# First attention of a two-layer language model tower: q and k from one-hot features and token tables, no v projection, a first phase for statistics

**Profile.** The page is one execution under the profiler, slowest core; times in us unless marked ns, Lnnn a source line. Parts: engine busy times, 40 slices in busy tenths (PEclk is TensorE's granted clock), DMA queues, the critical chain, the costliest instruction groups (busy, mean ns, idle before and its releaser), DMA issues. The chain is left out here.

```text
span 4122.1 us, 70706 instructions
## 1 busy us (share of the span) xinstructions
PE 3480.5 (84%) x19484; PEld 2358.1 (57%) x19549; DVE 2647.5 (64%) x7190; ACT 1821.5 (44%) x5749; POOL 1250.2 (30%) x1903
## 2 busy tenths in 40 slices
PE   5999999999999999998798989699975676676676
PEld 2666666666666666665576666366643455455454
DVE  4777777777777777774576766433334566566564
ACT  2555555555555555554343343133323443444443
POOL 3434343434343434341132323200003232232230
PEclk9999999999999999998799999799985666676676
DMA  1000000000000000000100000122224443443442
GB/s 56 3 2 3 2 2 3 2 3 2 3 2 3 2 3 2 3 1 23 66 30 22 31 26 33 61 86 88 87 69 91 93 99 90 95 100 86 97 98 55
DMA packets 208166, 166.80 MB, mean 40 GB/s; under 512 B 16059, under 2 KB 198098, under 8 KB 207570
## 3 DMA queue, kind: packets, MB, share of 16 engines
q1 hardware_dynamic: 195218, 130.73, 12.9%
q0 software_dynamic: 12864, 35.14, 2.8%
HBM read 86.92 MB, written 78.91 MB: 40 GB/s over the span
## 5 line engine op out<-in xcount | busy, mean ns | idle before, releaser
L315 PE MATMUL bank<-wqkv,xt 128*128 128x512 f32 x1536 | 746.6, 609 | 28.2 <-DVE t L597 27.7
L459 ACT ACTIVATE probs<-bank,nbias,qscale 128x128 f32<-128x128 f32 x1024 | 456.9, 471 | 173.6 <-DVE nbias L619 173.6
L262 POOL TENSOR_TENSOR rsh<-rtmp,neghalf 128x8 f32<-128x8 f32 x256 | 419.2, 1638 | 20.1
L315 PEld LDWEIGHTS bank<-wqkv,xt 128*128 128x128 f32 x1536 | 263.0, 191 | 235.0 <-issue 186.6
L617 DVE TENSOR_REDUCE smax<-bank 128x4 f32<-128x512 f32 x256 | 176.3, 689 | 288.3 <-PE bank L343 275.0
L1862 ACT ACTIVATE c_probs<-c_sc,c_nbias 128x128 f32<-128x128 f32 x512 | 197.4, 387 | 322.6 <-DVE c_nbias L1995 322.6
L261 POOL TENSOR_TENSOR rtmp<-ssq,eps 128x8 f32<-128x8 f32 x256 | 73.6, 288 | 794.8 <-DVE ssq L590 768.8
L366 PE MATMUL bank<-vbuf,probs_t 128*128 128x64 f32 x2048 | 258.9, 280 | 2.3
L366 PEld LDWEIGHTS bank<-vbuf,probs_t 128*128 128x128 f32 x2048 | 241.5, 194 | 24.8 <-DVE obuf L628 16.5
L1406 PE MATMUL bank<-b_w,b_nx 128*128 x544 | 246.6, 596 | 0.0
L395 PE MATMUL bank<-wo,ot 128*128 128x256 f32 x1024 | 236.1, 384 | 0.3 <-ACT ot L477 0.2
(11 more groups left out here) (309 smaller groups left out, 7456.7 us busy)
## 6 DMA issues: line engine op xcount, KB each, us to landing
scratch<-c_posb SPq DMA_DIRECT2D x32, 1032.0 KB, 8.4
c_shifted<-scratch SPq DMA_DIRECT2D x64, 512.0 KB, 4.8
b_x<-sorted_x SPq DMA_DIRECT2D x136, 128.0 KB, 2.1
sorted_y<-b_nx SPq DMA_DIRECT2D x136, 128.0 KB, 1.7
out<-c_res SPq DMA_DIRECT2D x32, 256.0 KB, 6.1
idm<-in_idm SPq DMA_DIRECT2D x64, 64.0 KB, 2.5
b_w<-in_l_ew SPq DMA_DIRECT2D x1, 4096.0 KB, 13.7
wqkv<-in_wqkv_t SPq DMA_DIRECT2D x1, 3072.0 KB
```

The lines of the kernel that those rows point to most:

```text
L262: g.tensor_tensor(out=rsh[:, c], in0=rtmp[:, 0:8], in1=neghalf[:, 0:8], op=ALU.pow).then_inc(rs_ready, 1)
L315: ins = t.matmul(bank[c % 2][:], xt[:, half, d], wqkv[:, d, c * BANK:(c + 1) * BANK], start=(d == 0), stop=(d == DC - 1))
L459: ins = a.activation(probs[:, g % 2, j], bank[4 + g % 2][:, j * TOK:(j + 1) * TOK], ACT.Exp, bias=nbias[:, g % 2, j:j + 1], scale=qscale[: ...
```

**Timings so far.**

| what | value |
|---|---|
| median of 3 runs | 4141.68 us |
| profiled execution, span | 4122.1 us |
| TensorE busy | 3480.5 us, 84% |
| VectorE, ScalarE, GpSimd busy | 2647.5, 1821.5, 1250.2 us |
| first matmul's wait for the weights | 22.2 us |
| first attention | from there to about 1925 us |

**Computes.**

```python
# embedding: V = 28
token_embeds = emb[input_ids]
pca_feat = _sliding_window_features(pca_lookup[input_ids], mask)     # mean over a window of 3
cont = pca_feat @ proj_w + proj_b
fused = concatenate([token_embeds, cont], -1) @ fus_w + fus_b
h = layernorm(fused) * ln_g + ln_b
# first attention: B, T, C = 64, 128, 256; H, D = 16, 64
x = layernorm(h)
q, k, v = split(einsum('btc,oc->bto', x, wqkv), 3, -1)               # to heads
q = _rope(_rmsnorm(q, q_norm_w), cos, sin)
k = _rope(_rmsnorm(k, k_norm_w), cos, sin)
attn = einsum('bhtd,bhsd->bhts', q, k) * D ** (-0.5)                  # causal, softmax
...
h = h + einsum('bte,ce->btc', out, wo)
```

**Modification.** The embedded row of a token is a linear function of a 64-wide feature row: a one-hot of the token (28 columns), a windowed weight over the tokens (28), and constants. So q and k are this row, scaled by the inverse deviations of the two norms, times a 64-row table made once from weights. A first phase builds features for all sequences, gets both variances as quadratic forms, writes the hidden rows and keeps the scaled features, plain and transposed, in SBUF. The attention weights multiply the feature rows instead of v, a column of ones gives the sum of the softmax, and one table of 1024 rows (v weights times output weights) replaces the output weights. Each step gets its features by SBUF-to-SBUF transfers. The two halves of a step's heads now share one set of PSUM banks over a pipeline of three stages, the query's scale is left to the exponential as before, and GpSimd does the sums of the rotation.

First phase (after the token tables are made):

```diff
+        def features(n):            # VectorE, 16 sequences each, 4 times
+            cur, win = x0[:, sl, 0:VOCAB], x0[:, sl, WIN:WIN + VOCAB]
+            turn(v.tensor_tensor(cur, *hot(1), ALU.is_equal))
+            v.tensor_tensor(win, cur, weight(1), ALU.mult)
+            for k in (0, 2):
+                turn(v.tensor_tensor(seen[:], *hot(k), ALU.is_equal))
+                turn(v.tensor_tensor(seen[:], seen[:], weight(k), ALU.mult))
+                ins = v.tensor_tensor(win, win, seen[:], ALU.add)
...
+        def quadratic(n):           # 4 sequences each, 16 times
+            turn(v.tensor_tensor(prod[:].rearrange("p (q i v) -> p q i v", i=2, v=64), b[:].rearrange("p (q i v) -> p q i v", i=2, v=64),
+                                 x, ALU.mult))
+            wait(dve, r_ready, 2 * n)
+            v.tensor_reduce(quad[:], prod[:].rearrange("p (q i v) -> p q i v", i=2, v=64), AX_X, ALU.add).then_inc(var_done, 1)
+        def second_variance(n):
+            dve.wait_ge(r_ready, 2 * n + 1)
+            turn(v.tensor_tensor(var2[:], quad[:, :, 1], cross, ALU.subtract))
+            turn(v.tensor_tensor(var2[:], var2[:], r1[:, n % 2], ALU.mult))
+            turn(v.scalar_tensor_tensor(var2[:], cross, 2.0, var2[:], ALU.mult, ALU.add))
+            turn(v.tensor_tensor(var2[:], var2[:], r1[:, n % 2], ALU.mult))
+            v.tensor_tensor(var2[:], var2[:], const, ALU.add).then_inc(var_done, 1)
+        def hidden_rows(n):
+            for q in range(4):
+                ins = v.scalar_tensor_tensor(h[:, (4 * n + q) * D:(4 * n + q + 1) * D], b[:, (q % 2) * D:(q % 2 + 1) * D],
+                                             r1[:, n % 2, q:q + 1], shift[:], ALU.mult, ALU.add)
+        for it in range(1, PGROUPS + 2):
+            if it - 1 < PGROUPS: quadratic(it - 1)
+            if it >= 2:
+                scale_features(it - 2)
+                hidden_rows(it - 2)
+            if it - 1 < PGROUPS: second_variance(it - 1)
...
+            turn(g.tensor_tensor(out=ptmp[:], in0=quad[:, :, 0], in1=eps5[:, 0:4], op=ALU.add))      # GpSimd, twice a group
+            g.tensor_tensor(out=r1[:, n % 2], in0=ptmp[:], in1=neghalf[:, 0:4], op=ALU.pow).then_inc(r_ready, 1)
```

The step on TensorE, ScalarE and VectorE:

```diff
-            for d in range(DC):
-                ins = t.matmul(bank[c % 2][:], xt[:, half, d], wqkv[:, d, c * BANK:(c + 1) * BANK],
-                               start=(d == 0), stop=(d == DC - 1))
+        def qk_proj(s, half, j, u):
+            wait(pe, rope_read, 4 * s + 2 * u)
+            for i in range(2):
+                rows = slice(64 * i, 64 * i + 64)
+                t.matmul(bank[i][:], xst_b[rows, half], tw[rows, u * BANK:(u + 1) * BANK], start=True, stop=True,
+                         skip_group_check=True).then_inc(qk_filled, 1)
...
+            q, a, b = it, it - 1, it - 2
+            if A: scores(a, 0)
+            if B:
+                p_transposes(b, 2)
+                values(b, half, None, 2)
+                p_transposes(b, 3)
+                values(b, half, None, 3)
+                o_transposes(b, 0)
+            if Q: qk_proj(q, half, j, 0)
+            if B:
+                o_transposes(b, 1)
+                out_proj(b)
+            if A:
+                qk_transposes(a, 1, 0)
+                qk_transposes(a, 1, 1)
+                p_transposes(a, 0)
+                values(a, other, j - 1 + half, 0)
+                p_transposes(a, 1)
+                values(a, other, None, 1)
+                scores(a, 1)
+            if Q:
+                qk_proj(q, half, j, 1)
+                qk_transposes(q, 0, 0)
+                qk_transposes(q, 0, 1)
...
-                ins = a.activation(probs[:, g % 2, j], bank[4 + g % 2][:, j * TOK:(j + 1) * TOK], ACT.Exp,
-                                   bias=nbias[:, g % 2, j:j + 1], scale=qscale[:, half, hd:hd + 1],
-                                   accum_out=psums[:, half, hd:hd + 1])
+                ins = a.activation(probs[:, g, j * TOK:(j + 1) * TOK], bank[4 + g % 2][:, j * TOK:(j + 1) * TOK], ACT.Exp,
+                                   bias=nbias[:, g % 2, j:j + 1], scale=qscale[:, half, g // 2, hd:hd + 1])
...
+            if B:
+                pt_copy(b, 2)
+                pt_copy(b, 3)
+            if A: exps(a_, other, 0)
+            if B: ot_copy(b, 0)
+            if A: exps(a_, other, 1)
+            if B: ot_copy(b, 1)
+            if Q:
+                square(q, 0, 0)
+                square(q, 0, 1)
             if A:
+                qkt_copy(a_, 1, 0)
+                qkt_copy(a_, 1, 1)
+                pt_copy(a_, 0)
+                pt_copy(a_, 1)
+            if Q:
+                square(q, 1, 0)
+                square(q, 1, 1)
+            if A: exps(a_, other, 2)
+            if Q:
+                qkt_copy(q, 0, 0)
+                qkt_copy(q, 0, 1)
+            if A: exps(a_, other, 3)
...
+            if A:
+                row_max(a, other, 0)
+                row_max(a, other, 1)
+                rope(a, 1, 0)
+            if B: o_norm(b, 1)
+            if A: rope(a, 1, 1)
+            if Q: rope(q, 0, 0)
+            if A: k_scale(a, 1)
+            if B: residual(b)
+            if Q: rope(q, 0, 1)
+            if A: o_norm(a, 0)
+            if Q: k_scale(q, 0)
+            if A:
+                row_max(a, other, 2)
+                row_max(a, other, 3)
```

More of the change, by code:

```diff
@@ L112, in program, with __init__, __call__ @@
             second_attention(ctx, block, shared, local, done, out)
+VROW = 28
+WIN = 32
+ONE = 29
+PGROUPS = SEQS // 4
+class Turn:
+    def __init__(self, eng, sem):
+        self.eng, self.sem, self.n = eng, sem, 0
+    def __call__(self, ins):
+        self.n += 1
+        ins.then_inc(self.sem, 1)
+        self.eng.wait_ge(self.sem, self.n)
 def first_attention(ctx, block, shared, local):
@@ new lines, in first_attention @@
+    mean1 = sb("mean1", [64, 1])
+    is_v, not_v = sb("is_v", [64, 1]), sb("not_v", [64, 1])
+    t0t = sb("t0t", [P, DC, 64])
+    t2t = sb("t2t", [P, DC, P])
+    idm = sb("idm", [SEQS, 2, TOK], I32)
+    idf, maskf = sb("idf", [SEQS, TOK + 2]), sb("maskf", [SEQS, TOK + 2])
+    msum = sb("msum", [SEQS, TOK])
+    winw = sb("winw", [SEQS, 3, TOK])
+    idw = sb("idw", [P, 6, SEQS])
+    x0 = sb("x0", [P, SEQS, 64])
+    seen = sb("seen", [P, 16, VOCAB])
+    xst = sb("xst", [64, SEQS * TOK])
@@ new lines, in first_attention @@
+    negmax, nbias = sb("negmax", [P, 2, 4]), sb("nbias", [P, 2, 4])
+    pinv = sb("pinv", [P, 2, 8])
+    big, small = wqkv[:].rearrange("p c n -> p (c n)"), wo[:].rearrange("p c n -> p (c n)")
+    roped, qkt, probs = (big[:, i * 4 * BANK:(i + 1) * 4 * BANK].rearrange("p (a b) -> p a b", a=4) for i in range(3))
+    probs_t, obuf = small[:, 0:2 * BANK].rearrange("p (a b) -> p a b", a=2), small[:, 2 * BANK:4 * BANK]
+    ot = sb("ot", [P, AH * AD // P, TOK])
+    xt0 = ot[0:64].rearrange("p a b -> p (a b)").rearrange("p (a b) -> p a b", a=2)
@@ L194, in first_attention @@
+    xst_in, xs_in = [sem(f"a_xst_in{i}") for i in range(2)], [sem(f"a_xs_in{i}") for i in range(2)]
+    qk_filled, sq_done, ssq_done, rs_ready = (sem(n) for n in ("a_qk", "a_sq", "a_ssq", "a_rs"))
+    rope_read, summed, k_done = sem("a_rope_read"), sem("a_summed"), sem("a_k")
     qkt_filled, qkt_evac = sem("a_qkt_filled"), sem("a_qkt_evac")
@@ L243, in hot_mean @@
[L243 to L262, removed]
-        def body(it, j, half, live):
[L265 to L276, removed]
+        pool.wait_ge(s_const, 8)
@@ new lines, in _, with head_rsqrt @@
+        for it in range(PGROUPS):
+            first_rsqrt(it)
+            second_rsqrt(it)
+        def head_rsqrt(s, half, u, i):
+            n = 4 * s + 2 * u + i
+            pool.wait_ge(ssq_done, n + 1)
+            wait(pool, rs_ready, n)
+            g.tensor_tensor(out=rtmp[:], in0=ssq[:, 2 * u + i], in1=(eps6 if i else eps64)[:, 0:8], op=ALU.add).then_inc(rtmp_done, 1)
+            pool.wait_ge(rtmp_done, n + 1)
+            if i:
+                wait(pool, k_done, 2 * (s - 1) + u + 1)
+                g.tensor_tensor(out=rsh[:, u], in0=rtmp[:], in1=neghalf[:, 0:8], op=ALU.pow).then_inc(rs_ready, 1)
+            else:
+                wait(pool, exp_done, 4 * (s - 2) + 2 * u + 2)
+                g.tensor_tensor(out=qscale[:, half, u], in0=rtmp[:], in1=neghalf[:, 0:8], op=ALU.pow).then_inc(rs_ready, 1)
@@ new lines, in rope_sum @@
+        def rope_sum(s, u, i):
+            pool.wait_ge(rope_read, 4 * s + 2 * u + i + 1)
+            if i == 0:
+                wait(pool, qkt_filled, 4 * (s - 1) + 2 * u + 1)
+                dst = roped[:, 2 * u]
+            else:
+                dst = y1[:, 1]
+            g.tensor_tensor(out=dst, in0=y1[:, i], in1=y2[:, i], op=ALU.add).then_inc(summed, 1)
+        def body(it, j, half, live):
+            if live(1):
+                for i in range(2):
+                    head_rsqrt(it - 1, 1 - half, 1, i)
+                    rope_sum(it - 1, 1, i)
@@ L277, in body @@
             if live(0):
```

(242 more changed lines are left out.)

426 lines of the change are left out of this document (143 added, 283 removed).

**Outcome.** Slower: a run takes 11.5% more time than it did.

The changed kernel takes 4617.02 us (median of 4 runs, 4613.43 to 4627.82) against 4139.31 us (4 runs). The ratio is 1.1153, 95% interval 1.1132 to 1.1173: 478 us more.

A forecast was written before the change was run, and what follows sets the result against it. TensorE was taken to bound the kernel before, a serial loop of about 28 us the new step. 4142 + 100 us at a 28.3 us step, moved by some clock loss to a step near 29.3, gave 4300 us, range 4080 to 4540.

The forecast's parts named there:

- TensorE bounds the step before: First attention of the kernel before: TensorE, busy 888 of 960 us at clock 1.00, bounds a step of about 28.6 us.
- Two thirds of the projection go, and its pairs overlap: Projection, 740 us busy before: two thirds of its records go; pairs left lie in separate row halves and may overlap.
- The new order is a serial loop of about 28 us, so the step hardly gets shorter: New step of the first attention: four head groups in series, 9.6 us, plus other work, about 28 us in all.
- the terms of the loop: New step: head groups 9.6 us, output projection 3.7, scores 1.7, projections 1.2, transposes 1.1, and waits of 3.5, 2.5, 3.5.
- 3.5 us for rotation and normalisation: New step, ahead of the first projection: about 3.5 us with TensorE idle.
- 2.5 for the transposes of the output and their hand-over: New step: 2.5 us for o_transposes, hand-over and copies.
- The clock: New step: TensorE busy about 70%, clock 0.70 as seen before at 68%; its half of the loop stretches up to 4 us.
- The first phase, 160 us at 5.5 us a group: New serial start: features, 16 groups at about 5.5 us each, then tables; 160 us where 26 stood, less one pipeline step.
- Sum: Whole kernel: 4142 + 100 us at a 28.3 us step; with some clock loss, a step near 29.3 and 4300 us.
- the strongest way to the other side: New step: hand-overs overlap more, the clock holds, step falls to 24 us, time to 3960 us; chance of faster 0.27.

**Why the prediction had the right side and missed the size.**

The kernel became 478 us slower. The main cause is TensorE's lost clock: the new step (one sequence of the first attention) has two long waits of TensorE, 4.0 us for exponentials and 2.2 us for rotation and normalisation, and from the first of them to its next dense stretch TensorE ran at a granted clock of 0.50 of full speed. With 13 matmuls of no use put into the two waits, the clock was 0.98 and the time 4227.3 us instead of 4617.0: 390 us. The rest, 90 us (100 by the two profiles), is the new first phase (163 us more until the first finished sequence) less a step that at full clock is a little shorter than the old one (28.36 against 29.28 us, 58 us over 63 steps).

- *TensorE bounds the step before, since it is busy 888 of 960 us.* Not borne out as it stands. With half of the old projection left out (12 of 24 records) TensorE's busy time fell by 4.6 us a step, and the step by 0.75, from 29.28 to 28.53 (one run); with 1.1 us less busy time on VectorE it fell by 0.14. So neither engine alone sets the step. A loop of about 28.5 us through several engines, right behind TensorE's 27 us, fits both runs; which operations close it is not shown. A busy share of 93% does not say what the engine's work is worth: half of the projection was worth 48 us in all. The old step was also read too short, as 28.6 us, and entered the sum as 28.3; by the additions that end each sequence it is 29.28.
- *Two thirds of the projection go, and its pairs overlap.* Held: 8 records a step instead of 24, and four records of 512 columns in the two row halves took 1.03 us, where four over all 128 rows took 1.88 before. The Trainium skill, "TensorEngine Tiling (Array Packing)", section "Theoretical Speedup", allows up to twice the speed at 64 rows; this trace agrees.
- *The new order is a serial loop of about 28 us, so the step hardly gets shorter.* The conclusion held: 28.36 us with the clock restored. That the order binds shows in the reordering: with both transposes of a pair ahead of both values, the same instructions took 29.70 us a step instead of 34.52, and the kernel 4306.4 us. By an estimate from TensorE's busy time about half of that came by the clock, which rose too, from 0.71 to 0.79; at a clock near 1.00 the reordering was worth at least 1.8 us (26.55 us a step at 0.95, with the first wait filled, against 28.36 at 0.98 in the given order with both filled). But the terms of the loop do not add up to 28: as listed they come to 30.8 us with each pair counted twice, or 26.8 counted once. Two of them were too large: 3.5 us for rotation and normalisation and 2.5 for the transposes of the output and their hand-over took 3.5 together with both waits filled. That 28 came out is in part luck.
- *The clock.* This is the step that failed, in its price. The sum took only about 1 us a step for the lost clock, with up to 4 as the worst. It cost 6.16 us (34.52 less 28.36). The half clock lies on the very stretch where TensorE's work is the loop: scores 2.08 us for 1.16, values 1.96 for 1.10, a projection 2.08 for 1.03. The Trainium skill, "TensorE: Matmul & The Clock Gate", section "HAM oscillation — how this bites in real kernels", tells the same of another kernel: idle gaps between bursts send the array back to half rate, and every next burst starts cold. The trace agrees: 4.00 us of waiting, then 0.50. The mean clock of 0.70 was read off another stretch of the kernel before, by its busy share, and it is what the changed steps show (0.70 to 0.71). That is luck as well: at 80% busy the clock was 1.00 in the old order with half the projection, and 0.87 in the new one with the first wait filled.
- *The first phase, 160 us at 5.5 us a group.* Too short: the first projection started at 202 us and a group took 9.21 us. The first finished sequence came 164 us later than before, where the sum had 100. The estimate was built on VectorE and GpSimd; the embedding on TensorE, 5.46 us at a clock of 0.50 to 0.56, lay in the same loop, since it waits for the hidden rows of the group ahead to leave its banks. How long the phase would be at full clock was not tried.
- *Sum.* 4300 us, up to 4540. The clock was taken 5.2 us a step too cheap, some 325 us over 63 steps, and the first phase 64 us too short; taking the old step as 28.3 us instead of 29.28 put back about 62. That the hand-overs would overlap more and the step fall to 24 us, the strongest way to the other side, was reached in no run: with reordering and the first wait filled, the step was 26.55 us and the time 4113.7 us (one run), about the kernel before.

**What to carry to other kernels.**

Before work is taken off a busy engine, ask what the step would be with that work left out: here 4.6 us of TensorE's 27.4 were worth 0.75 of the step. The matmuls that go away leave waits, and long ones are paid for twice: the two waits of 4.0 and 2.2 us stood in each step, and the half clock behind them cost another 6.16 us. Sum the loop at both prices, by rows at either level. Short waits spread over the step (up to 1.2 us, in a step that ran at full clock) cost no clock here, so order the work such that the waits stay short, and try a few idle matmuls in the long ones to see what the clock is worth.

**What the runs showed of the hardware that was not expected.**

- When the wait of 4.0 us was filled, the clock fell at the next one, of about 2.4 us, in the same step (0.63 over the 8 us behind it, 1.00 ahead of it); a filling of that one too brought 0.98. The first filling alone gave 227 of the 390 us.
- About the same busy time of TensorE came with different clocks: 802 of 1000 us in the old order with half the projection (clock 1.00, its longest waits there 1.2 us), and 795 of 1000 us in the new order with the first wait filled (0.87, a wait of 2.4 us).
- In the first phase of the changed kernel TensorE was busy 78 of 100 us and the granted clock was 0.56, with one wait of 1.91 us in each 9.21.
